# Expert numbers packed into register words, residual rows gathered per tile and outputs scattered straight to the result

## What was changed

There are 38 tiles instead of 39: tokens of expert 7 share the block of expert 6, since a row of expert 7 is scaled by zero. The expert numbers of eight tiles are packed as octal digits into one word, which TensorE's queue reads once in eight turns and takes apart by register arithmetic. A sorted row now carries its scale and its number as an integer, so that the number serves as an index where it lies. All turns are written out, with no hardware loop, and eight input buffers. The ordering stage stores the residual rows to `without_routed`; in the routed stage GpSimd gathers those of a tile, VectorE scales the down product and adds them, and GpSimd scatters the sum to the result. Row numbers above 4095 (padding) are skipped in both. The stage `finish` is gone.

```diff
--- before.py
+++ after.py
...
-RTILES = TILES + 7
+RTILES = TILES + 6
+PACK = 8
+WORDS = (RTILES + PACK - 1) // PACK
 TOKENS = NBATCH * SEQ
-ROW = D + 1
+ROW = D + 2
...
-        tau = sb("tau", [1, RTILES])
+        tau, octal = sb("tau", [1, WORDS * PACK]), sb("octal", [1, WORDS * PACK])
...
-        ct, both = sb("ct", [1, RTILES, 6]), sb("both", [1, RTILES + 2])
+        ct, packed = sb("ct", [1, WORDS * PACK, 6]), sb("packed", [1, WORDS])
+        held = sb("held", [P, NEXP])
...
+                for i in range(CH):
+                    sp.wait_ge(s_res, i + 1)
+                    sp.dma_start(BASE.rearrange("(b s) d -> b s d", b=NBATCH)[:, bass.ts(i, P), :]
+                                 .rearrange("b p d -> p b d"),
+                                 X[:, :, :].rearrange("p (b i) d -> p i b d", b=NBATCH)[:, i:i + 1, :, :]
+                                 .rearrange("p i b d -> p (i b) d")).then_inc(base_stored, 16)
...
-                gp.tensor_copy(Y4[:, :, D:D + 1], numbers[:].unsqueeze(2)).then_inc(s_num, 1)
+                gp.wait_ge(s_c, 64)
+                gp.tensor_copy(Y4[:].bitcast(I32)[:, :, D:D + 1], numbers[:].unsqueeze(2)).then_inc(s_num, 1)
...
-                step(dve.tensor_tensor(scale[:], sm[:], top[:], ALU.mult))
+                step(dve.tensor_tensor(Y4[:, :, D + 1], sm[:], top[:], ALU.mult))
...
-                step(dve.tensor_scalar(ti[:], run[k][:, TILES - 1, :], float(P - 1), None, ALU.add))
+                count = run[k][:, TILES - 1, :]
+                dve.memset(held[:, 7:8], 0.0)
+                dve.tensor_copy(held[:, 0:6], count[:, 0:6])
+                step(dve.tensor_tensor(held[:, 6:7], count[:, 6:7], count[:, 7:8], ALU.add))
+                step(dve.tensor_scalar(ti[:], held[:], float(P - 1), None, ALU.add))
...
-                step(dve.tensor_tensor(ct[:], tau[:].unsqueeze(2).broadcast_to([1, RTILES, 6]),
-                                       ends[j][0:1, 0:6].unsqueeze(1).broadcast_to([1, RTILES, 6]), ALU.is_ge))
-                step(dve.tensor_reduce(tau[:], ct[:], AX.X, ALU.add))
-                dve.memset(both[:, 0:2], 0.0)
-                step(dve.tensor_scalar(both[:, 2:], tau[:], float(NEXP), None, ALU.mult))
-                step(dve.tensor_tensor(both[:, 0:RTILES], both[:, 0:RTILES], tau[:], ALU.add))
-                step(dve.tensor_copy(experts[:], both[:]))
...
+                step(dve.tensor_tensor(tl[:, 7:8], tl[:, 6:7], count[:, 6:7], ALU.add))
...
+                step(dve.tensor_tensor(ct[:], tau[:].unsqueeze(2).broadcast_to([1, WORDS * PACK, 6]),
+                                       ends[j][0:1, 0:6].unsqueeze(1).broadcast_to([1, WORDS * PACK, 6]), ALU.is_ge))
+                step(dve.tensor_reduce(tau[:], ct[:], AX.X, ALU.add))
+                step(dve.tensor_tensor(tau[:], tau[:], octal[:], ALU.mult))
+                step(dve.tensor_reduce(packed[:], tau[:].rearrange("o (w k) -> o w k", k=PACK), AX.X, ALU.add))
+                step(dve.tensor_copy(experts[:], packed[:]))
...
+XBUFS, BBUFS = 8, 4
+def routed_experts(nc, WG, WU, WD, experts, YS, BASE, base_stored, out):
...
-        next_idx, idx = [[sb(f"{n}{i}", [P, 1], I32) for i in range(2)] for n in ("next_idx", "idx")]
-        xin, xT, sg, h, hT, ro = (two(n, s) for n, s in (
-            ("xin", [P, ROW]), ("xT", [P, P]), ("sg", [P, 512]), ("h", [P, HC, P]), ("hT", [P, HC, P]), ("ro", [P, D])))
+        xin = [sb(f"xin{i}", [P, ROW]) for i in range(XBUFS)]
+        xT, sg, h, hT, ro = (two(n, s) for n, s in (
+            ("xT", [P, P]), ("sg", [P, 512]), ("h", [P, HC, P]), ("hT", [P, HC, P]), ("ro", [P, D])))
+        base = [sb(f"base{i}", [P, D]) for i in range(BBUFS)]
...
-        def each_turn(eng, turn):
-            full = ("next", "this", "last", "before")
-            turn(0, 0, 0, full[:2])
-            turn(1, 1, 0, full[:3])
-            turn(2, 0, 1, full)
-            turn(3, 1, 1, full)
-            turn(4, 0, 2, full)
-            with eng.Fori(2, (RTILES - 4) // 2) as v:
-                turn(v * 2 + 1, 1, v, full)
-                turn(v * 2 + 2, 0, v + 1, full)
-            for t in range((RTILES - 4) // 2 * 2 + 1, RTILES + 2):
-                turn(t, t % 2, t // 2, [n for n, tile in zip(full, (t + 1, t, t - 1, t - 2)) if tile < RTILES])
-        def uses(par, half, ahead):
-            return half + (par + ahead) // 2 + 1
+        def loaded(eng, t):
+            eng.wait_ge(s_in[t % XBUFS], (t // XBUFS + 1) * 16)
+        def stored(eng, t):
+            if t >= 0:
+                eng.wait_ge(s_ro[t % 2], (t // 2 + 1) * 16)
         with nc.Block() as block:
             @block.sync
             def _(sp):
-                def load(t, k):
-                    sp.dma_start(xin[k][:], YS[bass.ts(t, P), :]).then_inc(s_in[k], 16)
-                load(0, 0)
-                load(1, 1)
-                def turn(t, par, half, which):
-                    if isinstance(t, int) and t == 0:
-                        sp.wait_ge(s_tx, 1)
-                        sp.wait_ge(s_ni, 1)
-                        load(2, 0)
-                    if not (isinstance(t, int) and t + 3 >= RTILES):
-                        sp.wait_ge(s_tx, t + 2)
-                        sp.wait_ge(s_ni, t + 2)
-                        load(t + 3, 1 - par)
-                each_turn(sp, turn)
+                for t in range(RTILES):
+                    stored(sp, t - XBUFS)
+                    sp.dma_start(xin[t % XBUFS][:], YS[bass.ts(t, P), :]).then_inc(s_in[t % XBUFS], 16)
             @block.gpsimd
             def _(gp):
@@ -1790,153 +1786,114 @@
                 gp.wait_ge(s_k, 1)
                 gp.affine_select(out=ident[:], in_=ident[:], compare_op=ALU.not_equal, fill=1.0, base=0,
                                  pattern=[[-1, P]], channel_multiplier=1).then_inc(s_k, 1)
-                def read_numbers(t, k, loads):
-                    wait_apart(gp, s_in[k], loads * 16, s_pass)
-                    gp.tensor_copy(next_idx[k][:], xin[k][:, D:D + 1]).then_inc(s_ni, 1)
-                def turn(t, par, half, which):
-                    if isinstance(t, int) and t == 0:
-                        read_numbers(0, 0, 1)
-                    if "last" in which:
-                        wait_apart(gp, s_ni, t, s_pass)
-                        if not (isinstance(t, int) and t < 3):
-                            wait_apart(gp, s_ro[1 - par], (uses(par, half, -1) - 1) * 16, s_pass)
-                        gp.tensor_copy(idx[1 - par][:], next_idx[1 - par][:]).then_inc(s_ix, 1)
-                    if "next" in which:
-                        if not (isinstance(t, int) and t < 1):
-                            wait_apart(gp, s_ix, t, s_pass)
-                        read_numbers(t + 1, 1 - par, uses(par, half, 1))
-                    if "before" in which:
-                        wait_apart(gp, s_oc, t - 1, s_pass)
-                        wait_apart(gp, s_ix, t - 1, s_pass)
-                        gp.indirect_dma_start(out=RO,
-                                              out_offset=bass.IndirectOffsetOnAxis(ap=idx[par][:, 0:1], axis=0),
-                                              in_=ro[par][:, :], in_offset=None).then_inc(s_ro[par], 16)
-                each_turn(gp, turn)
-                gp.wait_ge(s_ro[0], (RTILES + 1) // 2 * 16)
-                gp.wait_ge(s_ro[1], RTILES // 2 * 16)
+                for t in base:
+                    ins = gp.memset(t[:], 0.0)
+                ins.then_inc(s_zero, 1)
+                gp.wait_ge(s_zero, 1)
+                gp.wait_ge(base_stored, TPB * 16)
+                def number(t):
+                    return bass.IndirectOffsetOnAxis(ap=xin[t % XBUFS][:, D:D + 1].bitcast(I32), axis=0)
+                def gather(t):
+                    loaded(gp, t)
+                    reached(gp, s_oc, t - BBUFS + 1)
+                    gp.indirect_dma_start(out=base[t % BBUFS][:, :], out_offset=None, in_=BASE, in_offset=number(t),
+                                          bounds_check=TOKENS - 1, oob_is_err=False).then_inc(s_base[t % BBUFS], 16)
+                gather(0)
+                gather(1)
+                for t in range(RTILES):
+                    if t + 2 < RTILES:
+                        gather(t + 2)
+                    gp.wait_ge(s_oc, t + 1)
+                    gp.indirect_dma_start(out=out.rearrange("b s d -> (b s) d"), out_offset=number(t),
+                                          in_=ro[t % 2][:, :], in_offset=None,
+                                          bounds_check=TOKENS - 1, oob_is_err=False).then_inc(s_ro[t % 2], 16)
+                stored(gp, RTILES - 2)
+                stored(gp, RTILES - 1)
             @block.tensor
             def _(pe):
+                words = {}
+                def expert_of(t):
+                    return words[t // PACK] // PACK ** (t % PACK) % PACK
+                def transpose_in(t):
+                    loaded(pe, t)
+                    reached(pe, s_xt, t)
```

(182 more changed lines are left out.)

## The program it belongs to

```python
def _L1_ffn_ref(x, router_w, up_w, gate_w, down_w, shared_up_w, shared_gate_w, shared_down_w):
    ALPHA = 2.0
    TOP_K = 2
    logits = jnp.einsum('bsd,de->bse', x, router_w)
    probs = jax.nn.softmax(logits, axis=-1)
    topk_vals, topk_idx = jax.lax.top_k(probs, TOP_K)
    top1_val = topk_vals[..., 0]
    top1_idx = topk_idx[..., 0]
    hid = jnp.einsum('bsd,edh->ebsh', x, up_w) * jax.nn.silu(jnp.einsum('bsd,edh->ebsh', x, gate_w))
    Er = up_w.shape[0]
    mask = (top1_idx[None, :, :] == jnp.arange(Er)[:, None, None]).astype(x.dtype)
    routed = jnp.einsum('ebsh,ehd,ebs->bsd', hid, down_w, mask)
    shid = jnp.einsum('bsd,dh->bsh', x, shared_up_w) * jax.nn.silu(jnp.einsum('bsd,dh->bsh', x, shared_gate_w))
    shared = jnp.einsum('bsh,hd->bsd', shid, shared_down_w)
    return ALPHA * top1_val[..., None] * routed + shared
...
    x = x + _L1_ffn_ref(_layernorm(x, axis=-1), L1_ffn_router_w, L1_ffn_up_w, L1_ffn_gate_w, L1_ffn_down_w, L1_ffn_shared_up_w, L1_ffn_shared_gate_w, L1_ffn_shared_down_w)
```

## The kernel as it stood

| what | us |
|---|---|
| median of 3 runs (lowest, highest) | 1018.22 (1016.29, 1018.34) |
| the profiled execution, its span | 1020.81, 1019.1 |
| PE busy over the span | 869.0 (85%) |
| ordering stage, 752 to 843 us | PE busy 100.2 of the 106 us from 752 to 858 |
| routed stage and last stage | 843.5 to 1019.1 |
| VectorE busy, 920 to 950 us | 11.0 of 30 |
| ScalarE busy, 920 to 950 us | 9.2 of 30 |
| GpSimd busy, 920 to 950 us | 10.8 of 30 |
| granted TensorE clock, 858 to 980 us | 1.00 of full speed |
| DMA share, 920 to 950 us and 1001 to 1020 us | 0.13 and 0.77 |

### Its profile

One profiled execution on the slowest core, in us unless ns is written; L12 is line 12 of the kernel. 1 busy time (PEld: TensorE's weight loads), 2 busy tenths in 40 slices (PEclk: granted clock), 3 DMA queues, 4 the chain that ended last, 5 costly groups with the idle time before them and its releaser, 6 DMA issues. The chain is left out here.

```text
span 1019.1 us, 20556 instructions
## 1 busy us (share of the span) xinstructions
PE 869.0 (85%) x7067; PEld 456.5 (45%) x7068; DVE 682.0 (67%) x1181; ACT 484.7 (48%) x995; POOL 368.4 (36%) x622
## 2 busy tenths in 40 slices
PE   4764799999999999999648999999769998999980
PEld 2431133333333333333226677676536665555550
DVE  6996889989998999992065777777545232333333
ACT  2332178888888888888612222223122222333320
POOL 4554122322222222323125666666515602333330
PEclk9886599999999999999958999999869998999995
DMA  4596212212212112100131000000037101111105
GB/s 136 154 246 219 55 41 43 40 41 40 40 41 41 42 40 41 40 10 15 27 84 31 22 21 21 21 0 1 1 113 240 50 0 27 34 36 36 36 26 173
DMA packets 54989, 59.27 MB, mean 58 GB/s; under 512 B 11203, under 2 KB 36547, under 8 KB 54867
## 3 DMA queue, kind: packets, MB, share of 16 engines
q1 hardware_dynamic: 45234, 47.50, 18.0%
q10 hardware_dynamic: 7408, 6.10, 2.1%
q0 software_dynamic: 2272, 4.67, 1.5%
HBM read 35.89 MB, written 24.94 MB: 60 GB/s over the span
## 5 line engine op out<-in xcount | busy, mean ns | idle before, releaser
L584 DVE TENSOR_REDUCE b_mx<-b_mb 128x2 f32<-128x1024 f32 (+2 forms) x288 | 336.8, 1220 | 36.4 <-PE b_mb L723 32.8
L688 ACT ACTIVATE b_probs<-b_st 128x512 f32<-128x512 f32 (+1 forms) x512 | 262.8, 573 | 77.7 <-PE b_st L742 74.9
L762 PE MATMUL b_acc<-b_probs,b_Vq 128*32 128x256 f32 (+1 forms) x2560 | 180.2, 369 | 8.1 <-ACT b_raw L672 6.5
L648 POOL TENSOR_SCALAR_AFFINE_SELECT b_probs<-b_probs 128x512 f32<-128x512 f32 x128 | 80.3, 634 | 210.3 <-ACT b_probs L688 190.4
L723 PE MATMUL b_mb<-b_KS,b_QS 48*128 48x128 bf16 (+3 forms) x1152 | 119.0, 288 | 22.2 <-DVE b_mx L584 12.0
L742 PE MATMUL b_st<-b_QS,b_KS 51*128 51x512 bf16 (+3 forms) x768 | 124.9, 331 | 0.8 <-ACT b_probs L684 0.4
L762 PEld LDWEIGHTS b_acc<-b_probs,b_Vq 128*32 128x32 f32 x2560 | 56.7, 109 | 82.5 <-issue 49.9
L723 PEld LDWEIGHTS b_mb<-b_KS,b_QS 48*128 48x128 bf16 x1152 | 42.4, 97 | 112.6 <-issue 61.2
L742 PEld LDWEIGHTS b_st<-b_QS,b_KS 51*128 51x128 bf16 x768 | 42.7, 95 | 61.8 <-ACT b_probs L688 34.8
L1893 DVE COPY e_hT<-e_pH 128x512 f32<-128x512 f32 x39 | 27.0, 692 | 48.2 <-PE e_pH L1852 48.2
L684 ACT ACTIVATE b_probs<-b_st 128x256 f32<-128x256 f32 (+1 forms) x128 | 53.9, 489 | 10.0 <-PE b_st L742 9.6
(11 more groups left out here) (205 smaller groups left out, 1368.8 us busy)
## 6 DMA issues: line engine op xcount, KB each, us to landing
q_stacks<-a_parts SPq DMA_DIRECT2D x24, 256.0 KB, 3.3
k_stacks<-a_parts SPq DMA_DIRECT2D x24, 256.0 KB, 3.8
b_QS<-q_stacks SPq DMA_DIRECT2D x32, 192.0 KB, 3.5
b_KS<-k_stacks SPq DMA_DIRECT2D x32, 192.0 KB, 4.5
sorted_in<-in_pads SPq DMA_DIRECT2D x1, 2515.5 KB, 10.2
e_xin<-sorted_in SPq DMA_DIRECT2D x39, 64.5 KB, 1.8
attended<-b_raw SPq DMA_DIRECT2D x64, 36.0 KB
f_routed<-routed ACTq DMA_DIRECT2D x8, 256.0 KB, 5.1
```

The lines of the kernel that those rows point to most:

```text
L584: dve.tensor_reduce(out, bank[:].rearrange("q e (b k) -> q e b k", b=many), AX.X, ALU.max) \
L648: gp.affine_select(out=diag, in_=diag, compare_op=ALU.is_ge, fill=0.0, base=0, pattern=[[0, 4], [1, P]], channel_multiplier=-1).then_inc(s ...
L688: act.activation(out[:, 2 * ps[0] + e, 512 - w:512], st[n % SBANKS][:, 0:w], ACT.Exp, scale=QSCALE).then_inc(s_exp, 1)
L762: ins = pe.matmul(acc[32 * n:32 * n + 32, a:b], Vq[u % 2][:, j, n, :], probs[g % PBUFS][:, n, a:b], start=(j == 0 and h == 0), stop=(j == ...
```

## Forecast, written ahead of the run

A ring of waits, not TensorE, was taken to set the routed stage's pace. Savings of 20.7, 16 and about 2 us, less 2 us added, take off about 37 us: 982 us forecast, range 973 to 996.

## On the chip

New time over old: 0.9668, so faster.

The changed kernel takes 982.35 us (median; 981.62 to 986.91), the kernel before 1017.25 us in the same comparison. The ratio is 0.9668, with a 95% interval of 0.9636 to 0.97: 3.3% faster. The profiled execution took 982.27 us, its span is 980.5 us.

What follows compares the result with a forecast made beforehand.

Steps and rivals of the forecast that it cites:

- The last stage: End of the kernel: the stage from 1003.06 us to the span's end at 1019.1 goes, 16 us less.
- The ring: Routed stage: scatter landing, row-number copy, input buffer, load and transpose set the pace, 7.48 us for two tiles, 3.74 each.
- The pace after: Routed stage from tile 5: 33 steps of 3.74 us become 32 of 3.21, 20.7 us less, one tile among them.
- Register work on TensorE's queue: Register arithmetic on TensorE's queue, with slower indirect issues, covered by the upper part of the range 973 to 996 us.
- GpSimd with a gather and a scatter: Routed stage: two issues a tile take 2.5 us on GpSimd, under 3.21, so they should hide.
- the case in which the check doubles an issue: Bounds check doubles issue busy time: two take 4.5 us a tile, TensorE waits, about 1024 us; slower had chance 0.03.
- Work added ahead of the first tile: Last store of residual rows ahead of the first tile load, with a few more VectorE steps, adds an estimated 2 us.
- The end: After the last scatter's issue: the 4.9 us gap to the next stage stays as landing and closing time; 16 us go.
- the earlier last scatter: End of routed stage: the last scatter, held back by its buffers, is released sooner and saves about 2 us.

Runs made afterwards that it cites:

- the comparisons at 39 tiles: Changed kernel with an added 39th tile of padding (987.71 us), against the kernel before with four index buffers, turns written out (1001.86 us) or looped (1000.77 us).

## Review

### Why the prediction was right on the time, and what was wrong in its reasons

The time was right: 982 us was forecast and 982.35 us measured. One step of the reasoning was wrong. The last stage brought 13.2 us and not 16. That the two times agree to 0.4 us is luck: the terms of the forecast take 36.7 us off some 1019 us, whereas the medians fell by 34.9 us from 1017.25 us.

**What made the kernel faster.** About half of the gain is the pace of the tiles in the routed stage. With four index buffers in place of two, and nothing else, the kernel before went from 1017.5 to 1000.8 us (ratio 0.9826, interval 0.9772 to 0.988), and its tiles from 3.73 to 3.21 us, which is 17.2 us over the 33 steps from tile 5 to the last (123.16 and 106.01 us). The cause is a wait on GpSimd: an index copy that had to wait for the scatter just issued to land. The other two parts are the removed last stage, some 12 to 16 us net in the comparisons at 39 tiles, and one tile less, 3.2 us at the measured pace. Written-out turns and expert numbers read once in eight tiles brought nothing to the pace: 3.21 us a tile was reached with a hardware loop and a register read in every turn.

**The ring (wrong as stated).** The prediction took two scatters of the trace, 7.48 us apart, for one round through the input buffer, its load, the transpose and TensorE, two tiles long, and expected the eight input buffers to break it. It skipped the scatter between the two, which starts at 925.09 us. The ring closes on GpSimd alone, once a tile: scatter 0.97 us, landing 1.43, index copy 0.18, gap 0.26, number read 0.19, gap 0.67, and the next scatter, 3.70 us. In every other tile the first gap is 0.33 us and the round 3.78 us. The profile puts the last gap down to the finished tile, but that had ended 0.27 to 0.50 us ahead of the scatters, while the distance from the number read stayed at 0.66 to 0.68 us; with the turns written out 22 of 27 scatters are put down to the number read. The index copy overwrites the buffer of the scatter just issued and so waits until it has landed. TensorE only follows: a number read late frees an input buffer late, and the next tile's load lands just before its transpose. That the number came out right is luck: two rounds of the true ring are as long as the supposed one. With four index buffers and still two input buffers the kernel reached the full pace; input buffers were not what was short. That run takes the wait for the landing out of both rings; that the true one leaves TensorE and the input load out rests on the trace, in which the number read never waits for a load. Eight input buffers with two index buffers were not run. In the changed kernel the index lies in the loaded tile, which is overwritten eight tiles later, so the eight buffers do open the ring there, but as index buffers.

The Trainium skill, "Perfetto Trace Analysis", section "DMA Instruction — SWDGE (GPSIMD)", says that the profiled end of such an instruction is the end of descriptor generation and not of the data movement. This trace agrees: the instruction shows 0.97 us, and the copy that needed it landed waits 1.43 us more. The same skill's "DMA: Bandwidth & Descriptors", section "Anatomy of one DMA — SWDGE (gpsimd) path", puts a fixed 2.0 us on a DMA and most of it on the confirmation of the write; with its rate the 65,536 bytes of a scatter come to an estimated 2.15 us, against 0.97 + 1.43 = 2.40 us in this trace.

**The pace after (right).** 3.21 us a tile was read from the first turns, in which TensorE was full, and held for all 32 steps: 102.8 us measured, 102.7 forecast. The term was -20.7 us and measured -20.4.

**Register work on TensorE's queue.** The prediction let the upper part of its range cover it. The loop's registers cost nothing that can be measured here. Writing out the turns of the kernel before, with all waits on constants, left it at 1018.0 us (ratio 0.9991, 0.9962 to 1.002). In the kernel with four index buffers it took nothing off either (1001.9 us written out, 1000.8 us with the loop). The read of an expert number in each turn stayed in all of these; it hid behind a pace of 3.21 us.

**GpSimd with a gather and a scatter (right).** 2.5 us a tile was forecast, with two gaps. The two issues take 1.03 and 1.01 us, with 0.3 us between, 2.34 us; with a second such gap it would be 2.64 us. The rest of the 0.87 us ahead of a scatter is waiting. A scatter takes 0.04 us longer than before, when it had no bounds check; the case in which the check doubles an issue did not come about.

**Work added ahead of the first tile (2 us forecast).** From the ordering stage's first matmul to the first gate it is +1.4 us: 0.3 us in the ordering stage, 0.5 us until the first load is issued, 0.3 us until it has landed and 0.2 us until the first gate.

**A clock stretch that isn't the change's doing.** The first five tiles then ran 1.5 us faster, because less of them fell in a stretch at TensorE's lower clock level, 1.2 GHz: before, the granted clock was 0.50 from 848 to 854 us; after, it was 0.57 from 844 to 848 us and 1.00 from 848 us on. TensorE had been idle for 2.8 us before and 3.6 us after at the change of stages. But the length of the stretch at 0.50 differs without the change too: 6.8 us in the kernel before, 3.4 us in that kernel with its turns written out, as in the changed kernel, and 10.2 us with four index buffers, in one profiled execution each. The first five tiles take 19.1, 17.8 and 20.0 us in these three. What sets its length is open, and the 1.5 us are not counted as a gain. The ordering stage itself began 2.8 us earlier in the profiled execution, ahead of all changed code.

**The end (mis-sized).** The forecast took off 16 us for the last stage and kept the 4.9 us that lay between the last scatter's issue and the next stage. From the end of that issue to the end of the span it is now 7.8 us and not 4.9, so the stage's removal brought 13.2 us at this end. With 39 tiles the same piece is 8.0 us. What fills it stays open: no engine has an instruction there that the profile counts, and no run takes it away. The 2 us forecast for the earlier last scatter measured 2.1.

### What to carry to other kernels

A small tile that an indirect DMA reads its indices from is a buffer like any other: count its copies, and ask what rewrites it and after which landing. To find the ring that sets a pace, list every instance of its instructions in two tiles and check the period against each one; a ring that is two periods long and one that is a single period long give the same sum. Take the pace without the ring from turns that ran ahead of it, and before giving the cure to one of several changes, try the smallest alone.

### What the runs showed of the hardware

- An idle time can change its label with the form of the wait. The same idle time ahead of TensorE's input transpose was put down to "issue" in the kernel with loop registers (25.5 us over 27 tiles) and to the input's DMA in the kernel with the turns written out (23.6 us over 25 waits). Taken at its word, the first label points to the loop's register work, without which the kernel was no faster (ratio 0.9991).
- A scatter's label can name an engine that had finished earlier. It started 0.67 us after the last GpSimd instruction ahead of it, whether the label named that instruction or a tile that had ended 0.27 to 0.50 us before. Where the tile did come last, the scatter started 0.88 us after its end.
- From the end of the last scatter's issue to the first instruction of the next stage it was 4.93 us in the kernel before, 4.93 us with the turns written out and 4.94 us with four index buffers. Where the program ends after it, it was 7.8 and 8.0 us.
